# Smaller pieces for the weight staging and the last down weights, and eight places for x1, in an attention and expert layer on eight cores

## The edit

Four things are changed.

- The staging of the routed weights is cut from 24 transfers into 216, of 128 rows of one weight matrix each (8 + 8 for gate and up and 11 for down, per expert). They are issued a part at a time as the steps of attention advance, up to step 896, in place of one or two experts at a time. The attention weights of pair p are issued when pair p - 2 begins.
- x1's ring has 8 places in place of 4. The 4 new ones lie where the second set of routed products and the routed output rows (`prodR1`, `yb`) lie later, so ScalarE's first routed output and VectorE's first product of block 1 wait for the stores out of these places. The load of place d is issued after accumulation d - 6 in place of d - 2, and the first gathers of the routed weights are issued after 11 accumulations in place of 12.
- The down weights of the second half (`wdS1`) come in four parts for each half of the columns, one part for each of the gate and up weight loads 3 to 10 and behind the row gathers of that load, in place of two whole transfers ahead of the gathers at loads 4 and 7.
- VectorE's combine of token tile n comes after product 8 + 2n in place of 6 + 2n.

```diff
--- before.py
+++ after.py
@@ -27,6 +27,7 @@
 NBLK = OWN * 2 // BLK + E - 1
 NSLOT = NBLK * BLK
 NPR = (NFT + 1) // 2
+NPC = 2 * NDT + NFT
 UA, UR = 0, 2 * NFS
 UB = UR + NPR * NBLK
 DA, DR = 0, 16
@@ -204,7 +205,9 @@
         wdS = [[at(f"wdS{h}{i}", [128, NFS, 512], BF16, WD_AT[h][i]) for i in range(2)] for h in range(2)]
         prodS = [at("prodS0", [128, NFS, 1024], BF16, S2_AT + 16384),
                  at("prodS1", [128, NFS, 1024], BF16, SET_AT[1] + 16384)]
-        x1a = at("x1a", [128, 4, 512], F32, S2_AT + 83968)
+        x1aL = at("x1aL", [128, 4, 512], F32, S2_AT + 83968)
+        x1aH = at("x1aH", [128, 4, 512], F32, E_AT + 22528)
+        x1a = [(x1aH if i & 4 else x1aL)[:, i % 4, :] for i in range(8)]
         C_AT = SET_AT[0] + 45056
         gA = [at(f"gA{i}", [128, D], BF16, C_AT + 2048 * i) for i in range(2)]
         gB = [at(f"gB{i}", [128, D], BF16, C_AT + 4096 + 2048 * i) for i in range(2)]
@@ -268,8 +271,8 @@
         s_xsP, s_xsE = sem("xsP"), sem("xsE")
         s_gu, s_silu, s_prod = sem("gu"), sem("silu"), sem("prod")
         s_dn, s_dnE, s_ydE = sem("dn"), sem("dnE"), sem("ydE")
-        s_x1aL = [sem(f"x1aL{i}") for i in range(4)]
-        s_x1aS = [sem(f"x1aS{i}") for i in range(4)]
+        s_x1aL = [sem(f"x1aL{i}") for i in range(8)]
+        s_x1aS = [sem(f"x1aS{i}") for i in range(8)]
         s_ys = [sem(f"ys{i}") for i in range(2)]
         s_ac, s_cmb = sem("ac"), sem("cmb")
         s_acE = sem("acE")
@@ -319,8 +322,8 @@
             sp.wait_ge(s_xn2, NTO)
 
             def load_x1a(d):
-                sp.dma_start(out=x1a[:, d % 4, :],
-                             in_=x1s[d % 8, :, (d // 8) * 512:(d // 8 + 1) * 512]).then_inc(s_x1aL[d % 4], 16)
+                sp.dma_start(out=x1a[d % 8],
+                             in_=x1s[d % 8, :, (d // 8) * 512:(d // 8 + 1) * 512]).then_inc(s_x1aL[d % 8], 16)
 
             def load_xs(j):
                 sp.dma_start(out=xsN[j % 2][:],
@@ -332,13 +335,15 @@
             sp.wait_ge(s_sc, 512)
             load_xs(0)
             load_xs(1)
+            for d in range(4, 8):
+                load_x1a(d)
             for d in range(16):
                 sp.wait_ge(s_dnE, d + 1)
                 sp.dma_start(out=x1s[d % 8, :, (d // 8) * 512:(d // 8 + 1) * 512],
-                             in_=x1a[:, d % 4, :]).then_inc(s_x1aS[d % 4], 16)
-                if d >= 2 and d + 2 < 16:
-                    sp.wait_ge(s_x1aS[(d + 2) % 4], 16 * ((d + 2) // 4))
-                    load_x1a(d + 2)
+                             in_=x1a[d % 8]).then_inc(s_x1aS[d % 8], 16)
+                if d >= 2 and d - 2 < 8:
+                    sp.wait_ge(s_x1aS[(d - 2) % 8], 16)
+                    load_x1a(d + 6)
 
             for j in range(NBLK):
                 if j + 2 < NBLK:
@@ -353,8 +358,8 @@
             sp.wait_ge(s_ys[1], 16 * NBLK)
             sp.wait_ge(s_dn, DB)
             sp.dma_start(out=acc[:], in_=x1s[8:16].rearrange("t p d -> p t d")).then_inc(s_ac, 16)
-            for i in range(4):
-                sp.wait_ge(s_x1aS[i], 64)
+            for i in range(8):
+                sp.wait_ge(s_x1aS[i], 32)
 
             def load_ob(T):
                 sp.dma_start(out=obuf[:, T % 3, :], in_=x1s[T]).then_inc(s_obL[T % 3], 16)
@@ -415,27 +420,37 @@
             gp.wait_ge(s_bv, 16)
             gp.wait_ge(s_const, 3)
 
-            def stage(e):
-
+            def stage(i):
+
+                e, t = i // NPC, i % NPC
                 rows = slice(128 * e, 128 * (e + 1))
-                gp.dma_start(out=wgb[rows, :].rearrange("p (t f) -> p t f", f=F),
-                             in_=wg[e].rearrange("(t p) f -> p t f", p=128)).then_inc(s_stg, 16)
-                gp.dma_start(out=wub[rows, :].rearrange("p (t f) -> p t f", f=F),
-                             in_=wu[e].rearrange("(t p) f -> p t f", p=128)).then_inc(s_stg, 16)
-                gp.dma_start(out=wdb[rows, :].rearrange("p (t d) -> p t d", d=D),
-                             in_=wd[e].rearrange("(t p) d -> p t d", p=128)).then_inc(s_stg, 16)
+                if t < 2 * NDT:
+                    m, t = t // NDT, t % NDT
+                    gp.dma_start(out=(wgb, wub)[m][rows, t * F:(t + 1) * F],
+                                 in_=(wg, wu)[m][e, 128 * t:128 * (t + 1), :]).then_inc(s_stg, 16)
+                else:
+                    t -= 2 * NDT
+                    gp.dma_start(out=wdb[rows, t * D:(t + 1) * D],
+                                 in_=wd[e, 128 * t:128 * (t + 1), :]).then_inc(s_stg, 16)
 
             gp.wait_ge(s_xn, NTF - 10)
             load_pair(1)
-            for p in range(2, NPAIR):
-                if p == 2:
+            done = 0
+            for u in range(0, SPP * (NPAIR - 1), 4):
+                p = u // SPP + 2
+                if u:
+                    gp.wait_ge(s_pv, u)
+                else:
                     gp.wait_ge(s_qk0, NQK)
                     gp.wait_ge(s_v0, 8)
-                else:
-                    gp.wait_ge(s_proj, NJOB * (p - 2))
-                load_pair(p)
-                for e in ((0,), (1,), (2,), (3, 4), (5,), (6, 7))[p - 2]:
-                    stage(e)
+                if u % SPP == 0 and p < NPAIR:
+                    if p > 2:
+                        gp.wait_ge(s_proj, NJOB * (p - 2))
+                    load_pair(p)
+                till = NPC * E * (u + 4) // (SPP * (NPAIR - 1))
+                for i in range(done, till):
+                    stage(i)
+                done = till
 
             def load_ws(h, q):
 
@@ -444,6 +459,11 @@
             def load_wdS(h, dh):
 
                 gp.dma_start(out=wdS[h][dh][:], in_=swd[dh]).then_inc(s_wdS[dh], 16)
+
+            def load_wd1(i):
+
+                dh, f = i // 4, slice((0, 6, 11, 17)[i % 4], (6, 11, 17, 22)[i % 4])
+                gp.dma_start(out=wdS[1][dh][:, f, :], in_=swd[dh, :, f, :]).then_inc(s_wdS[dh], 16)
 
             gp.wait_ge(s_proj, NJOB * (NPAIR - 1))
             gp.wait_ge(s_projE, NJOB * (NPAIR - 1))
@@ -492,12 +512,12 @@
                                              in_offset=bass.IndirectOffsetOnAxis(ap=widx[:, j:j + 1], axis=0))
 
             gp.wait_ge(s_widx, 1)
-            gp.wait_ge(s_stg, 16 * 3 * E)
+            gp.wait_ge(s_stg, 16 * NPC * E)
             for j in range(NBLK):
                 b = j % 2
                 if j == 0:
                     gp.wait_ge(s_gu, 2 * UR)
-                    gp.wait_ge(s_dn, 12)
+                    gp.wait_ge(s_dn, 11)
                 elif j == 1:
                     gp.wait_ge(s_dn, 16)
                 else:
@@ -507,8 +527,8 @@
                 if j == 0:
                     gp.wait_ge(s_dn, 16)
                 elif j == 1:
-                    for i in range(4):
-                        gp.wait_ge(s_x1aS[i], 64)
+                    for i in range(8):
+                        gp.wait_ge(s_x1aS[i], 32)
                 else:
                     gp.wait_ge(s_dn, DR + 4 * (j - 1))
                 gather_w(wdR[b], wdb, j).then_inc(s_wdR[b], 16)
@@ -522,8 +542,6 @@
             for q in range(2, NFT):
                 gp.wait_ge(s_gu, 2 * (UB + 4 * (q - 1)))
                 load_ws(1, q)
-                if q in (4, 7):
-                    load_wdS(1, (q - 4) // 3)
                 for n in range(2 * (q - 2), min(NTO, 2 * (q - 1))):
                     T = (n + 8) % NTO
                     if n >= 2:
@@ -534,6 +552,8 @@
                     gp.indirect_dma_start(out=gB[n % 2][:], out_offset=None, in_=ysd[:, :],
                                           in_offset=bass.IndirectOffsetOnAxis(ap=sloti[:, 1, T:T + 1], axis=0)
                                           ).then_inc(s_gB[n % 2], 16)
+                if q >= 3:
+                    load_wd1(q - 3)
 
         def tensor_program(pe):
 
@@ -734,7 +754,7 @@
                     pe.wait_ge(s_ydE, 4 * NBLK - 1 + d)
                 elif h or d >= 2:
                     pe.wait_ge(s_dnE, 16 * h + d - 1)
-                pe.wait_ge(s_wdS[dh], 16 * (h + 1))
+                pe.wait_ge(s_wdS[dh], 16 + 64 * h)
                 for ft in range(NFS):
                     mm = pe.matmul(psD[n % 2][:], prodS[h][:, ft, T * 128:(T + 1) * 128],
                                    wdS[h][dh][:, ft, :], start=(ft == 0), stop=(ft == NFS - 1))
@@ -909,6 +929,9 @@
                 for i in range(NPR):
                     silu(UR + NPR * j + i, BLK * min(2, NFT - 2 * i))
                 for s in range(2):
+                    if j == 0 and s == 0:
+                        for r in range(4, 8):
+                            act.wait_ge(s_x1aS[r], 32)
                     if j:
                         act.wait_ge(s_ys[s], 16 * j)
                     for dh in range(2):
@@ -1041,6 +1064,9 @@
 
             def routed_prod(j, i):
                 u, w = UR + NPR * j + i, BLK * min(2, NFT - 2 * i)
+                if i == 0 and j == 1:
+                    for r in range(4, 8):
+                        dve.wait_ge(s_x1aS[r], 32)
```

(9 more changed lines are left out.)

## The program it belongs to

```python
# x: (4, 4096, 1024); 16 heads of 64; E=8 experts, K=2 of them per token, F=1408; shared expert 2*F wide
def attn(x):
    Q, K, V = circulant(x, wq), circulant(x, wk), circulant(x, wv)   # products with circulant matrices
    w = softmax(einsum('bqhd,bkhd->bhqk', Q, K) * 64 ** -0.5)
    return circulant(einsum('bhqk,bkhd->bqhd', w, V), wo)

def ffn(x):
    scores = softmax(x @ gate_w.T)
    topk_w, topk_i = top_k(scores, 2)
    topk_w = topk_w / (topk_w.sum(-1) + 1e-20) * 2.5
    y = sum over the two chosen experts of topk_w * (silu(x @ w_gate) * (x @ w_up)) @ w_down
    return y + (silu(x @ sw_gate) * (x @ sw_up)) @ sw_down

x = x + attn(layernorm(x))
x = x + ffn(layernorm(x))
```

## The kernel as it stood

| | us |
|---|---|
| median of 3 runs | 2499.14 |
| lowest, highest | 2496.97, 2503.53 |
| the profiled execution, its own time | 2522.79 |
| its span, slowest core (cores: 2483.6 to 2521.2) | 2521.2 |
| TensorE busy | 2312.5 (92%) |
| ScalarE busy | 1247.7 (49%) |
| VectorE busy | 793.3 (31%) |
| GpSimd's DMA queue, share of 16 engines | 62.9% |
| SyncE's DMA queue, share of 16 engines | 11.3% |

### Its profile

How to read it: one execution, slowest core, us unless ns; L and a number is a source line. 1 busy time by engine, 2 the same in 40 slices (tenths; PEclk the granted TensorE clock), 3 DMA queues, 4 the chain that set the end, 5 groups by cost and what they waited for, 6 DMA issues and landing times.

```text
span 2521.2 us, 51707 instructions; the slowest of 8 cores (2483.6 to 2521.2 us)
## 1 busy us (share of the span) xinstructions
PE 2312.5 (92%) x19749; PEld 1347.6 (53%) x19749; DVE 793.3 (31%) x1183; ACT 1247.7 (49%) x1466; POOL 226.1 (9%) x249
## 2 busy tenths in 40 slices
PE   5899989997899889989998996999999999997699
PEld 3555554544455454543344444777777777753344
DVE  7443433333333423334562110111111111114321
ACT  6799989997889878896611100121211111111110
POOL 1000000100001000030203200100100000102200
PEclk9999999999999988899999998999999999998899
DMA  8694979299996990062249729999999999958841
GB/s 241 110 103 93 150 132 108 35 108 107 111 99 73 108 109 4 2 143 76 83 109 193 151 84 297 324 331 326 327 328 322 329 325 331 317 138 182 198 116 58
DMA packets 90985, 427.25 MB, mean 169 GB/s; under 512 B 7408, under 2 KB 7424, under 8 KB 78592
## 3 DMA queue, kind: packets, MB, share of 16 engines
q0 software_dynamic: 52688, 329.04, 62.9%
q1 hardware_dynamic: 38064, 94.91, 11.3%
HBM read 482.66 MB, written 122.68 MB: 240 GB/s over the span
## 4 chain that ended last, share of the span: by engine, by line
PE 80%; DMA 8%; issue 5%; DVE 4%; ACT 2%; DVEq 0%; SPq 0%; POOL 0%; ACTq 0%; POOLq 0%
PE psO L643 17%; PE psD L787 9%; PE psGU L770 9%; PE psGU L763 9%; PE psS L625 8%; PE psP L599 6%; PE psD L739 6%; PE psP L605 4%; PE psGU L724 4%; PE psGU L717 4%; DMA gA<-ysd,sloti 3%; PE psX L659 2%; DMA x1a<-x1s 2%; DMA wS<-sgu 1%; ACT PT L885 1%
## 5 line engine op out<-in xcount | busy, mean ns | idle before, releaser
L885 ACT ACTIVATE PT<-psS 128x1024 bf16<-128x1024 f32 x1024 | 993.8, 1029 | 172.3 <-PE psS L625 163.2
L643 PE MATMUL psO<-PT,Vp 64*128 64x512 bf16 x4096 | 668.5, 389 | 48.2 <-DVE osb L988 30.4
L897 ACT ACTIVATE gs_sb<-psGU 128x512 bf16<-128x512 f32 x226 | 130.0, 575 | 763.6 <-PE psGU L763 427.0
L625 PE MATMUL psS<-QTp,KTp 64*128 64x512 bf16 x2048 | 420.0, 389 | 25.6 <-issue 13.2
L643 PEld LDWEIGHTS psO<-PT,Vp 64*128 64x128 bf16 x4096 | 230.3, 95 | 247.1 <-issue 195.6
L1049 DVE TENSOR_TENSOR prodR<-psGU,gs_sb 128x512 bf16<-128x512 f32 x138 | 89.2, 647 | 553.9 <-PE psGU L770 553.9
L770 PE MATMUL psGU<-xsT,wuR 128*128 128x256 bf16 x2024 | 246.2, 274 | 14.5 <-DVE prodR L1049 14.5
L763 PE MATMUL psGU<-xsT,wgR 128*128 128x256 bf16 x2024 | 245.2, 274 | 6.6 <-DMA wuR<-wub,widx 6.6
L787 PE MATMUL psD<-wdR,prodR 128*128 128x512 bf16 x1012 | 222.1, 379 | 3.0 <-DVE prodR L1049 1.0
L996 DVE RECIPROCAL invl<-osb 64x128 f32<-64x128 f32 x256 | 221.4, 912 | 3.1
L770 PEld LDWEIGHTS psGU<-xsT,wuR 128*128 128x128 bf16 x2024 | 199.3, 99 | 39.0 <-issue 14.8
(11 more groups left out here) (146 smaller groups left out, 1371.1 us busy)
## 6 DMA issues: line engine op xcount, KB each, us to landing
wgb<-wg POOLq DMA_DIRECT2D x8, 2816.0 KB, 43.0
wub<-wu POOLq DMA_DIRECT2D x8, 2816.0 KB, 72.4
wdb<-wd POOLq DMA_DIRECT2D x8, 2816.0 KB, 97.8
wS<-sgu POOLq DMA_DIRECT2D x22, 1024.0 KB
xst<-xf SPq DMA_DIRECT2D x32, 512.0 KB, 6.9
xsd<-zt SPq DMA_DIRECT2D x1, 11776.0 KB, 126.7
xsN<-xsd SPq DMA_DIRECT2D x23, 512.0 KB
ysd<-yb SPq DMA_DIRECT2D x46, 256.0 KB, 15.3
```

The costliest lines, as they stand in the source:

```text
L625: mm = pe.matmul(psS[g % 2][:, h * 512:(h + 1) * 512], KTp[b][rows, kt * 128:(kt + 1) * 128], QTp[b][rows, c * 512:(c + 1) * 512], start=T ...
L643: mm = pe.matmul(psO[:, o:o + 512], Vp[b][rows, kt, 64 * head:64 * head + 128], PT[rows, g % NPT, o:o + 512], start=(kt == 0 and not secon ...
L885: act.activation(PT[:, g % NPT, :], psS[g % 2][:], AF.Exp, bias=-12.0, scale=0.125).then_inc(s_exp, 1)
```

## Timing with the edit

The edit saved 2.4% of the run time.

| | before | changed |
|---|---|---|
| median, us | 2499.1 | 2441.2 |
| lowest, highest | 2497.0, 2503.5 | 2436.7, 2444.6 |
| ratio, with its 95% interval | | 0.9764 (0.9735 to 0.9793) |
| the profiled execution, its own time | 2522.8 | 2438.6 |
| its span, slowest core | 2521.2 | 2437.0 |

The change took 58 us off by the medians and 59 by the ratio. The profiled execution of before was some 20 us longer than its other runs, so the two spans differ by more (84 us) than the measured times do. Executions in which the cores of one die, or of both, ran at a lower clock and took longer are left out of every time in this text.

What follows compares the result with a forecast made beforehand. It took TensorE to be held by a late x1 load, VectorE's late products and, in attention, cast transfers. Terms 21 + 20 + 4 = 45 us off gave 2454 us, between 2430 and 2480.

Steps and rivals of the forecast that it cites:

- 21 us at the handover from the shared down projection to the routed blocks: First shared to routed down projection: eight places remove the 39.36 us x1 load; ideal 25 us, about 21 us off.
- 20 us in the last half: Last shared half: eight parts and a later combine bring back half of 39.9 us of idle TensorE, 20 us.
- 4 us in attention: Attention: evened-out cast transfers may shorten TensorE's short unexplained gaps, or bring them to the last stretch; 4 us off.
- short unexplained gaps: TensorE's gaps in attention, which evened-out cast transfers may shorten or bring to the last stretch; 4 us taken off.
- The share of 0.83: Early stretch of attention: the cast transfers fill 0.83 of it, against 0.25 of the last.
- The way to slower that it feared: Attention: 216 small transfers at a share near 1 slow some 50 fetches and loads over 1 us each; 2510 us, slower 0.03.
- an expectation that the first gathers set the pace: Routed blocks, a follow-up's theory: gathers one accumulation later make the last routed down projection and median 3 to 5 us later.
- The prediction's own reserve: Last half: bytes stay, 157 us of transfers, and part-wise loads sit ahead of the next gate and up weights.
- its 150 us of TensorE work: Last half: some 150 us of TensorE work left once its idle time goes, against 157 us of transfers.

## Afterwards

### Why the prediction was right in its sum and wrong in each of its terms

The prediction was 2454 us (2430 to 2480), from three terms: 21 us at the handover from the shared down projection to the routed blocks, 20 us in the last half, 4 us in attention. The time was 2441 us against 2499, and the terms measured 3 to 7, 7 to 9 and about 45 us. That the sum held is luck: an underrated term and two overrated ones offset each other.

**The main cause, attention (4 us said, 45 us measured).** With the paced staging alone put into the kernel before, it took 2457 us in place of 2502, and attention ended 49 us sooner. The staging casts 24 weight matrices from f32 to bf16 from DRAM to DRAM. Issued one or two experts at a time, it kept the DMA engines at a share of 1.0 for 80 to 240 us on end. TensorE's program is some 39,500 matmuls and weight loads, which arrive over a DMA queue in blocks of 16 KB. Where the share was 1.0 and TensorE ran the many small matmuls of the value projection, blocks came late and TensorE stood, mostly for 2 to 4 us at a time: all 108 gaps of 1 us or more, counted over 8 cores, end within 1.9 us after a block landed, and 107 of them lie inside that projection. The Trainium skill, "DMA: Bandwidth & Descriptors", section "Issuing engines are not separate DMA queues", says that transfers run on the same 16 DMA engines and interleave whichever engine starts them; these gaps agree with that for the instructions' blocks too. The gaps cost 36 us on a core before and 5 us after; the 5 are left where the clearing of the routed rows still fills the DMA engines beside the value projection. Of the other 20 of the 51 us by which attention ended sooner in the profiled executions, about 15 go with the clock. Before, it fell from 1.00 to 0.50 (1.2 GHz) 61 times over the 8 cores, 57 times during a gap or within 5 us of its end, and 6 times after; half of that time, an estimate of what it cost, is 17 us on the median core before and 2 after. The same estimate adds up for the two kernels with bursts of the paragraph below: against the changed one, gaps and clock make 34 and 87 us, and attention ended 35 and 86 us later. That the gaps bring the lower clock is argued from this order in time; no run set the clock by itself. About 5 of the 51 us stay open.

The cure is the pacing, not the size. With the same 216 small parts issued in bursts of 27, the gaps came back: 28.5 us of them, and 2477 us, with the bursts at the beginning of each pair; 65.8 us, and 2535 us, with the bursts begun 36 of 128 steps later, so that more of them runs beside the value projection, whose small matmuls use up a block of instructions every 6 to 9 us. The time for which the DMA engines were full beside that projection was 122 us in the one and 316 us in the other, 196 before and 41 in the changed kernel. The prediction saw TensorE's "short unexplained gaps" and a DMA share of 0.83, and took 4 us without pricing them; that is the step that failed. The gaps stood in the table of waits with their sum, 34 us, each at a full share; that was the term to work out. The share of 0.83, which it put down to the casts, holds the clearing of the routed rows too, and the clock of 0.93 late in attention belonged to two cores only. The way to slower that it feared, small parts at a share near 1 until attention ends, did not come: the share was 0.4 to 0.7 through most of attention.

**The handover (21 us said, 3 to 7 us kept).** Between the first shared and the first routed down projection the prediction saw a load of x1 that took 39 us beside the weight gathers, and took the stall behind it off. That much came: no load took over 12.7 us, and on the slowest core of the kernel before, as on four others, the stall was there. The other three cores never had it, and reached the first routed down projection after 98 to 104 us, near the 96.5 us of the changed kernel. The step that failed is the silent one, that what is gained there is still there at the end. The kernel before shows it core against core: the three without the stall were 20 us sooner at the first routed down projection than four of those with it, and 17 us slower from there to the last. The routed blocks need 9.7 MB each (three weight matrices of 2.88 MB, and 1.05 MB of rows in and out) in a pitch of 29.8 us, which is 325 GB/s, and the stretch moves 310 to 335 GB/s at a DMA share of 0.93 to 1.00. The stall let the gathers run ahead. Without it the first blocks run at a full queue: stores of the routed output took up to 36 us, and on the slowest core of the changed kernel ScalarE waited 37 us for them and TensorE about 15 us for ScalarE, rows and weights, so the way from the first to the last routed down projection became 12 us longer in the median core. With x1's ring put back to 4 places and the gathers one accumulation later, the last routed down projection came only 3.4 us later and the kernel took 3 us more, or 7 by the ratio to before, within the noise. With the gathers alone put later the last routed down projection came 0.9 us later, so an expectation that the first gathers set the pace fell as well; the rest of that continuous queue of gathers starts when the shared down projection ends, in either kernel. That this is why neither matters is argued, not tried. Of the 7.9 us between the two profiled kernels on the whole way, 4.5 are also there with the ring of 4 and the paced staging. Fewer cores stalled in that execution, three in place of five; what else they come from stays open.

**The last half (20 us said, 8 us measured).** With whole down weights ahead of the gathers and the earlier combine put back, the kernel took 2451 us, 7 to 9 us more. The step that failed is that half of the idle time, 20 us, would come back. The prediction's own reserve was right, that the bytes stay and that the parts now sit ahead of the next gate and up weights, but it took off too little for it, and its 150 us of TensorE work were too few: 170 us busy at a clock of 0.91 are about 155 at full clock. TensorE's wait of 37.8 us for VectorE's products went, and a wait of 25.5 us for the gate and up weights (0.9 us before) came in its place, at the same DMA share of 0.75. Halving the idle time was a guess; the parts' order in the queue would have shown that every part delays a load that TensorE itself needs within some 14 us (an estimate: 64 matmuls, of which 811 took 183 us there). Whether smaller parts or the later combine gave the 7 to 9 us was not tried.

### What to carry to other kernels

When a long matmul program shows idle gaps of 2 to 4 us that no semaphore explains, look at the DMA share in that window and at the instructions' own queue before calling them noise: a staging that is off the critical path can starve TensorE of instructions. Spread background transfers, or place them, so that the share stays near 0.6 rather than 1.0 beside stretches of many small matmuls, and judge by pacing rather than by size. Read a stall on every core before pricing it: here the slowest core had it and three others did not. A stall taken out just ahead of a stretch that moves its bytes at a share near 1.0 is mostly given back inside it, so count such a gain at the end of that stretch, not at its beginning.

### What the runs showed of the hardware

- Instruction blocks of 16 KB come over a DMA queue of their own. At a DMA share of 1.0 beside the value projection, which uses up a block in 7.6 us (median), they come late enough to stop TensorE for 1 to 7.1 us at a time, 66 us in one attention in the worst placing tried.
- At the same share the projections of queries and keys (a block in 13 us) and the routed blocks (15.5 us) show next to none of these gaps, and at a share of 0.4 to 0.7 there is none of 1 us or more in the value projection either.
- TensorE goes on 1.3 to 1.4 us (median) after the block has landed.
- With these gaps the granted clock fell from 1.00 to 0.50: 96 times over 8 cores in the worst placing, every time during a gap or within 5 us of its end.
- With ring and order unchanged, a load of 256 KB beside the weight gathers took 33 to 40 us on five cores and at most 14 to 18 us on three, in one execution.
- A store of 256 KB that lands in 2 us when the DMA engines have room took up to 36 us beside the weight gathers.
